# Splitting a group's node rows into two float32r parts before they are put at their columns, in a five-layer graph network

## The diff under test

`combine` now makes three VectorE operations: the sum `rows` as before, a copy of it rounded to float32r (`rows_high`), and the difference of the two (`rows_low`), which is the exact remainder. `place` is float32r too. `place_group` makes two products with it, one for each part, which add up in the same PSUM bank; both are single-pass products, where the float32 product before took several passes. To make room, the second layer's convolution weights leave `w` and are loaded into a tile of their own, which with `ones_all` shares its room with tiles that are used later; there is one load more at the start.

```diff
--- before.py
+++ after.py
@@ -113,17 +113,17 @@
 assert LAST % (2 * X_PARTS) == 0 and ALL_EIGHTHS % 2 == 0 and SET == 4
 
 
-W_FOLD, W_HH, W_ENC1, W_ENC2, W_DEC1, W_DEC2 = 0, 3, 7, 8, 10, 11
-W_CONV = (9, 6, 12, 13, 14)
-W_BLOCKS = 15
-W_LATER = 7
+W_FOLD, W_HH, W_ENC1, W_ENC2, W_CONV0, W_DEC1, W_DEC2 = 0, 3, 6, 7, 8, 9, 10
+W_CONV = (8, 14, 11, 12, 13)
+W_BLOCKS = 14
+W_LATER = 6
 
 B_ENC1, B_ENC2, B_IH, B_HH, B_DEC1 = 0, 1, 2, 5, 8
 B_COLS = 9
 R, Z, N = 0, 1, 2
 DUMP_ROWS = P
 G_STEPS = 11
-N_LOADS = 4
+N_LOADS = 5
 N_EDGE_LOADS = 4
 N_CONSTS = 14
 N_FLAGS = 5
@@ -313,7 +313,12 @@
         b = sb("b", [P, B_COLS])
         b_rz = sb("b_rz", [P, 2])
         b2_all = sb("b2_all", [P, H])
-        ones_all = sb("ones_all", [P, P])
+        before_rows = ExitStack()
+        ones_and_conv = before_rows.enter_context(nc.sbuf_tensor("ones_and_conv", [P, P + H], F32))
+        before_rows.close()
+        ones_all, second_conv = ones_and_conv[:, 0:P], ones_and_conv[:, P:P + H]
+        rows_high = sb("rows_high", [P, H], F32R)
+        rows_low = sb("rows_low", [P, H], F32R)
         ones_bf = sb("ones_bf", [P, 1], BF16)
         identity = sb("identity", [P, P])
         src_all = sb("src_all", [P, TILE_COLS], I16)
@@ -325,7 +330,7 @@
         src_stage = sb("src_stage", [P, ITER_TILES], I32)
         dst_stage = sb("dst_stage", [P, ITER_TILES])
         rows = sb("rows", [P, H])
-        place = sb("place", [P, WINDOW])
+        place = sb("place", [P, WINDOW], F32R)
         running = sb("running", [P, SUM_COLS])
         chunk_sum = sb("chunk_sum", [P, CHUNK])
         strip_sum = sb("strip_sum", [P, CHUNK])
@@ -502,6 +507,8 @@
         selected = sem("selected")
         summed = sem("summed")
         combined = sem("combined")
+        rows_there = sem("rows_there")
+        rows_split = sem("rows_split")
         placed = sem("placed")
         agg_added = sem("agg_added")
         chunk_moved = sem("chunk_moved")
@@ -929,7 +936,8 @@
 
         @block.scalar
         def _(act):
-            for to, of in ((src_i, src), (w[:, :], weights), (b[:, :], biases), (b2_row, dec_b2)):
+            for to, of in ((src_i, src), (w[:, :], weights[:, 0:W_BLOCKS * H]), (second_conv, weights[:, W_BLOCKS * H:(W_BLOCKS + 1) * H]),
+                           (b[:, :], biases), (b2_row, dec_b2)):
                 act.dma_start(to, of).then_inc(loaded, 16)
 
             for layer in range(LAYERS):
@@ -1368,7 +1376,11 @@
                 wait(dve, placed, g)
                 ops.tensor_scalar(place[:, :], numbers[:, :], place_cols[:, bass.ds(c * STEPS + s, 1)], None, ALU.is_equal)
                 dve.wait_ge(summed, g + 1)
-                ops.tensor_reduce(rows[:, :], agg_ps[s % 2][:, 0:2 * H].rearrange("p (i f) -> p f i", i=2), AX_X, ALU.add).then_inc(combined, 1)
+                ops.tensor_reduce(rows[:, :], agg_ps[s % 2][:, 0:2 * H].rearrange("p (i f) -> p f i", i=2), AX_X, ALU.add).then_inc(rows_there, 1)
+                dve.wait_ge(rows_there, g + 1)
+                ops.tensor_copy(rows_high[:, :], rows[:, :]).then_inc(rows_split, 1)
+                dve.wait_ge(rows_split, g + 1)
+                ops.tensor_tensor(rows_low[:, :], rows[:, :], rows_high[:, :], ALU.subtract).then_inc(combined, 1)
                 if (s + 1) % SLOTS == 0 and not (isinstance(c, int) and c == LAST):
                     stage_src(c + 1, s // SLOTS)
 
@@ -1648,7 +1660,7 @@
             pe.wait_ge(loaded, 16 * N_LOADS)
             for layer in range(LAYERS):
                 wait(pe, fold_out, layer - 1)
-                mm(fold_ps[layer % 2][:, 0:3 * H], wblock(W_CONV[layer]), w[:, W_FOLD * H:(W_FOLD + 3) * H], start=True, stop=True).then_inc(fold_sum, 1)
+                mm(fold_ps[layer % 2][:, 0:3 * H], second_conv if layer == 1 else wblock(W_CONV[layer]), w[:, W_FOLD * H:(W_FOLD + 3) * H], start=True, stop=True).then_inc(fold_sum, 1)
             pe.wait_ge(consts, N_CONSTS)
 
             for i in range(FIRST_COLS):
@@ -1730,7 +1742,8 @@
             def place_group(k, c, s):
 
                 pe.wait_ge(combined, c * STEPS + (k.group + s + 1))
-                mm(placed_ps[s % 2], rows[:, :], place[:, :], start=True, stop=True, skip_group_check=True).then_inc(placed, 1)
+                mm(placed_ps[s % 2], rows_high[:, :], place[:, :], start=True, stop=False, skip_group_check=True)
+                mm(placed_ps[s % 2], rows_low[:, :], place[:, :], start=False, stop=True, skip_group_check=True).then_inc(placed, 1)
 
             def gates(v, j, a, complete, h, h_ready):
                 n = j * P
@@ -2003,8 +2016,8 @@
     x_pad = np.zeros((NODES_PAD, H), np.float32)
     x_pad[:N_NODES] = np.asarray(x)
     conv = [np.asarray(L0_gnn_conv_w)[layer].T for layer in range(LAYERS)]
-    blocks = [np.asarray(L0_gnn_gru_wih).T, np.asarray(L0_gnn_gru_whh).T, conv[1], np.asarray(L0_gnn_enc_w1).T, np.asarray(L0_gnn_enc_w2).T,
-              conv[0], np.asarray(L0_gnn_dec_w1).T, np.asarray(L0_gnn_dec_w2).T, conv[2], conv[3], conv[4]]
+    blocks = [np.asarray(L0_gnn_gru_wih).T, np.asarray(L0_gnn_gru_whh).T, np.asarray(L0_gnn_enc_w1).T, np.asarray(L0_gnn_enc_w2).T,
+              conv[0], np.asarray(L0_gnn_dec_w1).T, np.asarray(L0_gnn_dec_w2).T, conv[2], conv[3], conv[4], conv[1]]
     bias = [np.asarray(v).reshape(-1, H) for v in (L0_gnn_enc_b1, L0_gnn_enc_b2, L0_gnn_gru_bih, L0_gnn_gru_bhh, L0_gnn_dec_b1)]
     arrays = {
         "x": x_pad,
```

## The program it belongs to

```python
def step(h, w):                       # five layers, w = conv_w[layer]
    m = h @ w
    agg = jax.ops.segment_sum(m[src], dst, num_segments=n_nodes)
    gi = agg @ gru_wih.T + gru_bih
    gh = h @ gru_whh.T + gru_bhh
    ir, iz, i_n = jnp.split(gi, 3, axis=1)
    hr, hz, h_n = jnp.split(gh, 3, axis=1)
    r, z = sigmoid(ir + hr), sigmoid(iz + hz)
    n = tanh(i_n + r * h_n)
    return (1.0 - z) * n + z * h

h = relu(layernorm(x))
h = relu(h @ enc_w1.T + enc_b1) @ enc_w2.T + enc_b2
h = five steps of h
out = relu(relu(h) @ dec_w1.T + dec_b1) @ dec_w2.T + dec_b2
return x + sigmoid(out)
```

## Baseline

| | before |
|---|---|
| median of 3 runs | 5232.73 us (5229.25 to 5241.36) |
| the profiled execution | 5231.9 us, its span 5230.2 us |
| PE busy | 4697.2 us (90%) |
| POOL busy | 3763.3 us (72%) |
| ACT busy | 3621.6 us (69%) |
| PEld (weight loads) busy | 3528.5 us (67%) |
| DVE busy | 2298.5 us (44%) |
| mean granted TensorE clock | 0.957 of full speed |
| chain that ended last, by engine | POOL 46%, PE 24%, issue 17%, DMA 5%, ACT 4%, DVE 3% |

### One profiled run, no edit

How to read it: one execution, slowest core, us unless ns; L and a number is a source line. 1 busy time by engine, 2 the same in 40 slices (tenths; PEclk the granted TensorE clock), 3 DMA queues, 4 the chain that set the end, 5 groups by cost and what they waited for, 6 DMA issues and landing times.

```text
span 5230.2 us, 63622 instructions
## 1 busy us (share of the span) xinstructions
PE 4697.2 (90%) x21332; PEld 3528.5 (67%) x21332; DVE 2298.5 (44%) x5897; ACT 3621.6 (69%) x3301; POOL 3763.3 (72%) x3931
## 2 busy tenths in 40 slices
PE   5489999999799999988999999899999979999997
PEld 2256666666577777766777776677777767777775
DVE  7577777877423333332333333323333333333333
ACT  3367777877577777756777766667777757777773
POOL 2577777777477777776777777677777767777776
PEclk8789999999899999999999999999999999999998
DMA  6888888989877777787777779677777876777774
GB/s 204 276 235 255 258 259 265 263 248 278 262 221 221 224 224 221 228 274 232 219 225 220 220 226 294 212 217 228 223 224 222 264 244 212 218 213 218 212 226 139
DMA packets 700236, 1218.94 MB, mean 233 GB/s; under 512 B 272657, under 2 KB 429330, under 8 KB 699810
## 3 DMA queue, kind: packets, MB, share of 16 engines
q1 hardware_dynamic: 511888, 700.98, 43.9%
q0 software_dynamic: 187616, 512.28, 32.0%
q10 hardware_dynamic: 434, 1.81, 0.1%
HBM read 1025.79 MB, written 188.94 MB: 232 GB/s over the span
## 4 chain that ended last, share of the span: by engine, by line
POOL 46%; PE 24%; issue 17%; DMA 5%; ACT 4%; DVE 3%; SPq 1%; POOLq 0%; DVEq 0%; ACTq 0%
POOL messages L886 46%; PE four_ps L1820 11%; PE four_ps L1804 4%; PE agg_ps L1726 3%; ACT counts L1058 3%; DMA messages<-table,src_stage 2%; ACT room L1038 1%; DMA h_old<-states 1%; DMA raw<-adjacency 1%; SPq L670 1%; DMA adjacency<-room 1%; PE agg_ps L1733 1%; PE r_ps L1765 0%; DVE gate_r L1248 0%; PE z_ps L1765 0%
## 5 line engine op out<-in xcount | busy, mean ns | idle before, releaser
L886 POOL DMA_INDIRECT messages<-table,src_stage x3887 | 3729.5, 959 | 1382.1 <-issue 1166.1
L1058 ACT ACTIVATE counts<-raw 128x2048 fp32r<-128x2048 uint8 x1736 | 2840.4, 1691 | 590.6 <-PE four_ps L1820 435.1
L1820 PE MATMUL four_ps<-counts,parts 128*128 128x512 f32 x12152 | 3039.9, 404 | 71.8 <-ACT counts L1058 41.6
L1820 PEld LDWEIGHTS four_ps<-counts,parts 128*128 128x128 f32 x12152 | 2293.5, 191 | 646.5 <-issue 150.1
L1347 DVE TENSOR_TENSOR selection<-agg_ps,dst_stage 128x1024 fp32r<-128x1024 bf16 (+1 forms) x489 | 594.9, 1217 | 2220.9 <-PE agg_ps L1733 2219.8
L1726 PE MATMUL agg_ps<-messages,selection 128*128 128x256 f32 x3887 | 635.3, 309 | 263.5 <-DMA messages<-table,src_stage 263.3
L1726 PEld LDWEIGHTS agg_ps<-messages,selection 128*128 128x128 f32 x3887 | 540.1, 200 | 304.3 <-DMA messages<-table,src_stage 303.2
L1038 ACT ACTIVATE room<-four_ps 128x392 uint16<-128x392 f32 x832 | 362.9, 495 | 168.3 <-PE four_ps L1804 138.9
L1371 DVE TENSOR_REDUCE rows<-agg_ps 128x128 f32<-128x256 f32 x489 | 204.1, 417 | 299.6 <-PE agg_ps L1726 299.5
L998 ACT ACTIVATE gate_r<-r_ps,b_rz 128x512 f32<-128x512 f32 (+1 forms) x125 | 84.8, 678 | 309.2 <-PE r_ps L1748 269.3
L1733 PE MATMUL agg_ps<-place,rows 128*128 128x192 f32 x978 | 243.4, 330 | 15.7 <-DVE rows L1371 15.6
(11 more groups left out here) (203 smaller groups left out, 3096.3 us busy)
## 6 DMA issues: line engine op xcount, KB each, us to landing
raw<-adjacency SPq DMA_DIRECT2D x868, 448.0 KB
adjacency<-room SPq DMA_DIRECT2D x104, 784.0 KB, 6.1
parts<-table SPq DMA_DIRECT2D x35, 1792.0 KB, 13.4
messages<-table,src_stage POOLq DMA_INDIRECT x3887
table<-table_stage SPq DMA_DIRECT2D x108, 512.0 KB, 5.7
h_old<-states SPq DMA_DIRECT2D x120, 256.0 KB, 5.3
states<-h_new SPq DMA_DIRECT2D x108, 256.0 KB, 4.9
table<-room SPq DMA_DIRECT2D x12, 512.0 KB, 3.0
```

The source lines that it names most:

```text
L886: nc.gpsimd.indirect_dma_start(messages[:, slot, t, :, :].rearrange("p i f -> p (i f)").bitcast(F32), None, table[k.layer % 2], bass.Indir ...
L1058: nc.scalar.activation(to, raw[:, p % 2, :, a * EIGHTH:e * EIGHTH].rearrange("p q (k d) -> p k q d", d=EIGHTH), ACT.Copy).then_inc(expande ...
L1820: last = mm(strip_ps, parts[:, block, half, :], counts[:, 0 if k.first else p % 2, at, :], start=(p == 0 and at == 0 and half == 0), stop= ...
```

## On the chip

Change in run time: +0.19%.

The changed kernel took 5243.69 us (median of 29 runs, 5235.91 to 5251.88) against 5233.55 us of the kernel before (29 runs, 5226.77 to 5243.56): a ratio of the times of 1.0019, 95% interval 1.0013 to 1.0024, about 10 us slower. The forecast was 5239 us, range 5221 to 5264 us, and no change. The profiled executions are single runs, and their spans scatter by several us as the runs do: a difference of their totals is a rough witness.

What follows compares the result with a forecast made beforehand. GpSimd's indirect gathers were taken to set the pace. From 5232.7 us, less 6 for returned waits for PE, plus 2 at layer ends and 10 for slowed gathers, came 5239 us, range 5221 to 5264.

Steps and rivals of the forecast that it cites:

- the chances: Whole kernel: faster 0.17, same 0.50, slower 0.33.
- Gathers set the pace, and TensorE's saving turns into waiting for messages: GpSimd: gathers and issue gaps fill 4929 of 5230 us; nearly all PE time saved becomes more waiting for messages.
- PE saves 21 to 78 us, 6 us of which return: Placing: 978 records save at least 21, about 78 us; 6 of POOL's 41.0 us of waits for PE return.
- The hidden latency shows at five layer ends, 5 x 0.5 = 2 us: Two dependent DVE steps per group before placing: hidden by other PE products except where a layer ends, 2 us.
- VectorE's added work slows the gathers, 10 us of at most 49: Gathers beside at most 272 us more VectorE work: at most 49 us lost, a fifth taken, 10 us.
- The moved block and the fifth load cost nothing that shows: Weights' loading: the moved weight block and one load more were given no visible cost.
- the rate of 0.18 us per us of VectorE work: Gathers beside VectorE's 512-element operations: 1.15 us instead of 0.94, so 0.18 us lost per us of VectorE work.

## Looking back

### Why the prediction was right, and where its terms were off

The main cause of the 10 us is that the change buys TensorE time, of which this kernel can use almost nothing, with VectorE work and a load that lengthen the path of GpSimd's gathers: the added copy and subtraction, with the old float32 product, cost about 13 us over the load alone (5247.73 against 5234.42 us on the same chip). With the second layer's weights loaded apart and nothing else changed the kernel stood at 1.0005 (0.9996 to 1.0014) of the time before; with copy and subtraction too, at 1.0031 (1.0022 to 1.0040); with the single-pass products in place of the old one, which is the whole change, at 1.0019 (1.0013 to 1.0024). So the load costs about 3 us, which the run times alone do not tell from nothing, and the products give back about 6 us, where the two intervals still touch. The time and the chances were right, and the closeness is partly luck: the layers' ends cost about 6 us where 2 were forecast and the load 2.5 to 3 where nothing was, against about 6 instead of 10 for the gathers.

- **Gathers set the pace, and TensorE's saving turns into waiting for messages.** Right. With the single-pass products but no split PE was busy for 44.0 us less than before, and the time was 1.0002 (0.9993 to 1.0011) of it.
- **PE saves 21 to 78 us, 6 us of which return.** The saving was 39.4 us by the busy times of PE. Without the split the products gained about 2 us (5234.42 to 5232.36 us, within the uncertainty), with the split about 6 us (1.0031 to 1.0019), so 6 us is possible and not shown. The traces do not settle it: GpSimd waited for TensorE 41.0 us before, 51.2 us with the load apart alone, 30.7 us with the single-pass products but no split, and 39.5 us after.
- **The hidden latency shows at five layer ends, 5 x 0.5 = 2 us.** The place was right, the size too small (5 x 0.5 is 2.5, and one such delay per layer was too few). The stretch from the sum to the placing grew by 0.59 us, and each later layer's wait for the table by 1.0, 1.1 and 1.8 us (20.98 to 21.96, 20.92 to 22.00, 20.44 to 22.25 us); from the start of the last gather to the end it went from 27.0 to 28.8 us. Together 5.7 us. The first layer's end, the fifth, shows no such cost: its wait was 42.0 us before and 41.1 after. Single waits scatter by 1 to 2 us, but over all eight kernels the waits and the end together average 93.5 us in the three that have the split on the path in the later layers and 87.5 us in the other five. The group before the last has its split on the same in-order VectorE too, ahead of the GRU's operations; that this makes up the rest is a reading of the timeline and was not tried alone. With the split moved behind the release of the product the three later waits went back to 63.9 us (62.3 before, 66.2 after, 68.7 with the split and the float32 product ahead of the placing).
- **VectorE's added work slows the gathers, 10 us of at most 49.** The size was of the right order, the place and the way were not. The two operations took 260 us in all, and the gathers were busy for 8.3 us longer, 7.6 of these in the first layer (mean of one 974 to 983 ns). In the later layers, with three quarters of the added operations, the mean stayed 955 ns. Four kernels with the split in the first layer have 982 to 984 ns there, and four without it 972 to 976 ns: 8 us more busy time, of which about 3 us is made up by shorter gaps between the gathers. In time, the split in the first layer alone cost 0.0011 (6 us) over the load alone. The step that failed is the rate of 0.18 us per us of VectorE work, taken from 512-element operations and spread over all groups. Nor are the lengthened gathers those beside the added operations. Counted over the timeline of after, the 145 gathers of the first layer with the copy or the subtraction beside them took 0.966 us on average, the other 786 took 0.987 us, and before the change all 931 took 0.976 us; the other three kernels with the split there show the same (0.964 to 0.969 against 0.986 to 0.989 us). The rise sits in the first layer's gathers that have only other VectorE work beside them: their mean went from 0.977 to 0.986 us beside the operations that build the counts, and from 1.01 to 1.06 us beside the GRU's 128x512 float32 operations. That the added operations shift this work against the gathers is a reading that was not tried alone. The row below, in mid-layer after the change, shows a gather that both operations lie beside, at its normal 0.94 us:
```profile
3003.77 0.94 POOL L893 DMA_INDIRECT messages<-table,src_stage  x1 [0.30 <-issue]
3003.93 0.23 DVE L1381 CAST rows_high<-rows 128x128 fp32r<-128x128 f32 x1
3004.19 0.29 DVE L1383 TENSOR_TENSOR rows_low<-rows,rows_high 128x128 fp32r<-128x128 f32 x1
```
  Gathers over 1.0 us beside them do occur in the first layer, 15 of the 145, where 172 of the other 786 are as long (before: 155 of 931). One of the 15:
```profile
575.24 1.05 POOL L893 DMA_INDIRECT messages<-table,src_stage  x1 [0.30 <-issue]
575.39 0.42 DVE L1379 TENSOR_REDUCE rows<-agg_ps 128x128 f32<-128x256 f32 x1
575.84 0.23 DVE L1381 CAST rows_high<-rows 128x128 fp32r<-128x128 f32 x1
576.11 0.29 DVE L1383 TENSOR_TENSOR rows_low<-rows,rows_high 128x128 fp32r<-128x128 f32 x1
576.32 0.32 DVE L1488 TENSOR_SCALAR room<-w,room 128x392 bf16<-128x392 f16 x1
```
  The Trainium skill ("SBUF — State Buffer", section "Who interferes with whom") says that a copy from SBUF to SBUF can take a port pair that VectorE shares with GpSimd and block the writing of descriptors for its whole length. The trace of after shows no such block by this 237 ns copy: gathers with the copy and not the subtraction beside them took 0.95 us on average in the first layer (32 of them) and in the later ones (91), as those with no VectorE operation beside.
- **The moved block and the fifth load cost nothing that shows.** Wrong: 2.5 us. In the code PE, POOL, ACT and DVE each wait for all of these loads, and one load more moved the first fold product from 10.50 to 12.89 us and the first gather from 161.94 to 164.48 us; with the load apart alone it was 12.36 us. The runs of that kernel, 3 us above before, agree with it, though their interval holds zero.

By the traces the sum of after is: start +2.5, first layer up to the second's first gather -0.1 (7.6 us more in the gathers' busy time, against 2.9 us less gap between them, 3.9 us less waiting for PE and 0.9 us less waiting for the table), ends of the later layers +5.7, the gather stretches of the four later layers +0.6 together (929.6, 929.0, 929.5, 929.9 us before and 929.2, 929.2, 929.4, 930.7 after): 8.7 us, the difference of the spans. It has to add up, since it is one trace laid against one, and it confirms no single term. In the first layer above all: its gather stretch lay between 1204.6 and 1224.7 us over all eight kernels. That the added work costs something there rests on the gathers' means in all eight and on the run times, and the latter are not clear of noise for this part alone.

### What to carry to other kernels

Where an engine's queue of gathers is the pace, time saved on TensorE becomes waiting for messages; ask first what the change puts on the start, on the end of each stage and beside the gathers, since there it is paid. What it does to the gathers is not read from the added operations alone: it can show beside other work of the same engine. An operation added on a hidden path is exposed again wherever the pipeline drains: count the drains, and the in-order engine's other work in them. A load added to a group that everybody waits for is a cost of its own, even at 64 KB.

### What the runs showed of the hardware that was not expected

VectorE work between SBUF tiles does not slow GpSimd's gathers in proportion to its length. In the later layers 372 copies of 0.24 us and as many subtractions of 0.29 us left the gathers' mean at 955 ns. In the first layer, with 117 of each, the mean rose from 974 to 983 ns, and yet the 145 gathers that had one of them beside took 0.966 us, less than the 0.987 us of the other 786. In single rows a gather with a subtraction starting 0.87 us behind its own start took 1.05 us, and one with both operations 0.16 and 0.42 us behind it took 0.94 us. What in the gather makes the difference was not tried.
